# Order of the first projections: by weight rows instead of keys first, values second

### What does this kernel compute?

```python
k = (encoder_hidden_states @ Wk + bk).reshape(b, se, NKV, HD).transpose(0, 2, 1, 3)   # 4 heads of 128
v = (encoder_hidden_states @ Wv + bv).reshape(b, se, NKV, HD).transpose(0, 2, 1, 3)
k = _rmsnorm(k, kn_w)
scores = jnp.einsum('bhsd,bhed->bhse', q, k) * scale   # + mask
probs = jax.nn.softmax(scores, axis=-1)
out = jnp.einsum('bhse,bhed->bhsd', probs, v)   # then @ Wo
```

### What was edited?

For the first two chunks the index n of a weight load (and of its cast and low part) now runs over the row half first: keys rows 0 to 127, values rows 0 to 127, keys rows 128 to 255, values rows 128 to 255. The matmuls follow the same order. The casts and low parts of the context's two halves stand between those of the weights. The fourth low part now stands before the first bias addition. Of the three filler calls' pairs (one after the first row half, two after the second) one is left, after the bias row's matmul. The load of the context's second half is issued after that of the bias row.

```diff
--- before.py
+++ after.py
@@ -355,7 +355,7 @@
         @block.sync
         def _(sp):
             def load_kv(n):
-                kv, c = divmod(n, KC)
+                c, kv = divmod(n, 2)
                 cols = slice(kv * NKV * HD, (kv + 1) * NKV * HD)
                 sp.dma_start(w_raw[:, c, cols], a["w_kv"][c * P:(c + 1) * P, cols]).then_inc(wk_in[n], 16)
 
@@ -504,25 +504,31 @@
                 act.copy(chi[:, j], ctx_raw[:, j]).then_inc(c_hi, 1)
 
             def weights_high(n):
-                kv, c = divmod(n, KC)
+                c, kv = divmod(n, 2)
                 cols = slice(kv * NKV * HD, (kv + 1) * NKV * HD)
                 act.wait_ge(wk_in[n], 16)
                 act.copy(whi[:, c, cols], w_raw[:, c, cols]).then_inc(w_hi, 1)
 
 
-            for c in range(KC):
+            def first_context(c):
                 act.dma_start(ctx_raw[:, 0, c], a["ctxT"][:, 0, c]).then_inc(ctx0_in[c], 16)
+
+            def first_context_high(c):
+                act.wait_ge(ctx0_in[c], 16)
+                act.copy(chi[:, 0, c], ctx_raw[:, 0, c]).then_inc(c_hi, 1)
+
+            first_context(0)
             act.dma_start(bk_row[:1, :], a["L0_bk"]).then_inc(bk_in, 16)
+            first_context(1)
             act.dma_start(ident[:, :], a["ident"]).then_inc(id_in, 16)
             weights_high(0)
-            for c in range(KC):
-                act.wait_ge(ctx0_in[c], 16)
-                act.copy(chi[:, 0, c], ctx_raw[:, 0, c]).then_inc(c_hi, 1)
+            first_context_high(0)
             weights_high(1)
+            first_context_high(1)
             weights_high(2)
+            weights_high(3)
             act.wait_ge(bk_spread, 1)
             act.copy(bk[:CH, :], ps[4][:CH, :]).then_inc(bk_ready, 1)
-            weights_high(3)
             ctx_high(1)
 
             def keys_high(c):
@@ -776,10 +782,10 @@
 
             pe.wait_ge(ones_set, 1)
             keep_clock(WARM, 7, ones[:, :])
-            for kv in range(2):
-                for kc in range(KC):
+            for kc in range(KC):
+                for kv in range(2):
                     for m, (t, w) in enumerate(THREE(chi, clo, whi, wlo)):
-                        pe.wait_ge((w_hi, w_lo, w_hi)[m], KC * kv + kc + 1)
+                        pe.wait_ge((w_hi, w_lo, w_hi)[m], 2 * kc + kv + 1)
                         if kv == 0:
                             pe.wait_ge((c_hi, c_hi, c_lo)[m], kc + 1)
                         for c in range(2):
@@ -788,12 +794,10 @@
                                            start=kc == 0 and m == 0, stop=kc == KC - 1 and m == 2)
                             if kc == KC - 1 and m == 2:
                                 mm.then_inc((k_done, v_done)[kv], 1)
-                    if kv == 0 and kc == 0:
-                        keep_clock(1, 7, ones[:, :])
+                    if kc == 0 and kv == 1:
                         pe.wait_ge(bk_in, 16)
                         pe.matmul(ps[4][:CH, :], ones[:1, :CH], bk_row[:1, :], start=True, stop=True).then_inc(bk_spread, 1)
-                    elif kv == 0:
-                        keep_clock(2, 7, ones[:, :])
+                        keep_clock(1, 7, ones[:, :])
             for c in range(2, NC):
                 project(0, c)
                 if c >= SLOTS:
@@ -1159,18 +1163,21 @@
                 dve.tensor_tensor(clo[:, j], ctx_raw[:, j], chi[:, j].bitcast(F32), ALU.subtract).then_inc(c_lo, 1)
 
             def weights_low(n):
-                kv, c = divmod(n, KC)
+                c, kv = divmod(n, 2)
                 dve.wait_ge(w_hi, n + 1)
                 cols = slice(kv * NKV * HD, (kv + 1) * NKV * HD)
                 dve.tensor_tensor(wlo[:, c, cols], w_raw[:, c, cols], whi[:, c, cols].bitcast(F32), ALU.subtract).then_inc(w_lo, 1)
 
 
             dve.memset(ones[:, :], 1.0).then_inc(ones_set, 1)
-            weights_low(0)
-            for c in range(KC):
+            def first_context_low(c):
                 dve.wait_ge(c_hi, c + 1)
                 dve.tensor_tensor(clo[:, 0, c], ctx_raw[:, 0, c], chi[:, 0, c].bitcast(F32), ALU.subtract).then_inc(c_lo, 1)
+
+            weights_low(0)
+            first_context_low(0)
             weights_low(1)
+            first_context_low(1)
 
             def keys_low(c):
                 dve.wait_ge(kt_hi, c + 1)
@@ -1191,9 +1198,9 @@
                 dve.tensor_tensor(ktok[:CH, c % SLOTS, :], ps[c % 2][:CH, :], bk[:CH, :], ALU.add).then_inc(k_biased, 1)
 
             weights_low(2)
+            weights_low(3)
             dve.wait_ge(bk_ready, 1)
             bias_keys(0)
-            weights_low(3)
             bias_keys(1)
             ctx_low(1)
             for c in range(NC):
```

### Where does the old version spend its time?

The page is one execution under the profiler, slowest core; times in us unless marked ns, Lnnn a source line. Parts: engine busy times, 40 slices in busy tenths (PEclk is TensorE's granted clock), DMA queues, the critical chain, the costliest instruction groups (busy, mean ns, idle before and its releaser), DMA issues.

```text
span 177.5 us, 3927 instructions; the slowest of 8 cores (176.6 to 177.5 us)
## 1 busy us (share of the span) xinstructions
PE 173.1 (98%) x1601; PEld 137.6 (78%) x1601; DVE 119.3 (67%) x335; ACT 92.1 (52%) x146; POOL 39.9 (23%) x45
## 2 busy tenths in 40 slices
PE   7999999999999999999999999999999999999994
PEld 7678876487877798997999887888788864237993
DVE  0496887789999996849863176865788566796000
ACT  3484465378984699590972424743698701002220
POOL 0007987738860090000400020001000002000000
DMA  6799999800000293699818999929400049700000
GB/s 149 189 295 324 307 339 244 200 17 2 4 0 0 66 270 142 203 292 279 288 66 185 304 278 302 279 66 237 90 4 4 4 135 268 279 0 0 4 0 17
DMA packets 14387, 27.19 MB, mean 153 GB/s; under 512 B 767, under 2 KB 11441, under 8 KB 13346
## 3 DMA queue, kind: packets, MB, share of 16 engines
q1 hardware_dynamic: 13866, 26.59, 51.5%
q10 hardware_dynamic: 504, 0.35, 1.0%
HBM read 26.88 MB, written 0.06 MB: 152 GB/s over the span
## 4 chain that ended last, share of the span: by engine, by line
PE 88%; DMA 5%; ACT 4%; DVE 1%; issue 1%; SPq 0%
PE psum L722 16%; PE psum L772 10%; PE psum L1109 6%; PE psum L1083 6%; PE psum L1008 5%; PE psum L904 5%; PE psum L704 5%; PE psum L825 5%; DMA wo<-in_L_Wo 5%; PE psum L918 5%; PE psum L1022 4%; PE psum L786 3%; PE psum L836 3%; PE psum L734 3%; PE psum L745 2%; PE psum L1094 2%
## 5 line engine op out<-in xcount | busy, mean ns | idle before, releaser
L473 POOL TENSOR_TENSOR k_r<-k_var,minus_half 125x4 f32<-125x4 f32 x12 | 14.1, 1175 | 19.4 <-DVE k_var L1210 19.3
L772 PE MATMUL psum<-kT_hi_lo,qT_hi 128*112 128x500 f32 x48 | 16.5, 401 | 0.3 <-issue 0.2
L722 PE MATMUL psum<-w_hi,ctx_hi 128*125 128x512 f32 x40 | 16.7, 417 | 0.0
L1254 DVE CUSTOM_DVE_ANT_0 probs<-psum,mask 112x500 f32<-112x500 f32 x24 | 15.7, 674 | 0.4 <-issue 0.4
L722 PE MATMUL psum<-w_lo,ctx_hi 128*125 128x512 f32 x40 | 15.8, 395 | 0.0
L722 PE MATMUL psum<-w_hi,ctx_lo 128*125 128x512 f32 x40 | 15.8, 394 | 0.0
L825 PE MATMUL psum<-probsT,v 125*128 125x224 f32 x64 | 14.3, 357 | 0.0
L558 ACT ACTIVATE k_sq<-k_tok 125x512 f32<-125x512 f32 x12 | 7.5, 632 | 12.1 <-DVE k_tok L1191 12.1
L590 ACT ACTIVATE probs<-probs,s_neg_max 112x1500 f32<-112x1500 f32 x8 | 12.3, 1546 | 2.3 <-DVE s_neg_max L1259 2.3
L488 POOL TENSOR_SCALAR f_w_raw<-f_w_raw,w_scale 128x2048 f32<-128x2048 f32 x3 | 6.7, 2234 | 30.3 <-DVE w_scale L1184 30.3
L596 ACT COPY probsT<-psum 125x448 f32<-125x448 f32 x13 | 6.6, 530 | 13.2 <-PE psum L836 13.2
(11 more groups left out here) (250 smaller groups left out, 403.5 us busy)
## 6 DMA issues: line engine op xcount, KB each, us to landing
e_w<-in_e_w SPq DMA_DIRECT2D x5, 1024.0 KB, 9.5
e_w<-in_e_w SPq DMA_DIRECT2D x6, 768.0 KB, 13.0
wq<-in_L_Wq SPq DMA_DIRECT2D x1, 2048.0 KB, 15.5
wo<-in_L_Wo SPq DMA_DIRECT2D x4, 512.0 KB, 8.3
e_b<-in_e_b SPq DMA_DIRECT2D x2, 748.0 KB, 9.1
e_w<-in_e_w SPq DMA_DIRECT2D x2, 640.0 KB, 12.5
ctx_raw<-in_ctxT SPq DMA_DIRECT2D x5, 250.0 KB, 9.3
w_raw<-in_w_kv SPq DMA_DIRECT2D x4, 256.0 KB, 6.6
```

Of the source, the lines that this page charges most:

```text
L473: pool.tensor_tensor(r, kvar[:, c % SLOTS, :], mhalf[:CH, 0:NKV], ALU.pow).then_inc(kr_ready, 1)
L722: mm = pe.matmul(ps[2 * kv + c % 2][:CH, :], t[:, c // PC, kc, c % PC * CH:(c % PC + 1) * CH], w[:, kc, kv * NKV * HD:(kv + 1) * NKV * HD] ...
L772: mm = pe.matmul(ps[m % 3][:TT, 0:SB], qq[:, 2 * u:2 * u + 2, :].rearrange("p h s -> p (h s)"), kT[:, u // 2, part, n * SB:(n + 1) * SB], ...
L1254: dve.tensor_tensor_reduce(out=probs[:TT, u % 4, n * SB:(n + 1) * SB], in0=ps[m % 3][:TT, 0:SB], in1=mask[:TT, n * SB:(n + 1) * SB], scale ...
```

### What were the times without the change?

| what | value |
|---|---|
| median of 3 runs | 179.72 us (179.33 to 179.92) |
| profiled execution, its own time | 179.56 us |
| its span, slowest core | 177.5 us (176.6 to 177.5 over the cores) |
| TensorE matmul busy | 173.2 us, 98% of the span |
| VectorE / ScalarE / GpSimd busy | 119.3 / 92.2 / 39.9 us |
| granted TensorE clock | 0.999 to 1.000 on each core |
| chain that ended last | PE 96%, DVE 1%, ACT 1% |

### Did it help?

The kernel needs nearly the same time, 0.39% more.

The changed kernel takes 1.0039 times the time of the kernel before (95% interval 1.0026 to 1.0053), which on 179.6 us is 0.7 us more, about 180.3 us. The median of the 11 executions that are left is 180.04 us against 179.59 us before, 0.45 us more.

What follows compares the result with a forecast made beforehand. TensorE was taken as the limit; its early gain of 0.45 to 0.6 us would be used up by the first chunk's late serial chain, leaving +0.5 us: 180.2 us forecast, range 179.3 to 181.0 us.

Steps and rivals of the forecast that it cites:

- TensorE is the limit: First 14 us and further on: the chain of waits holds only TensorE work, so early loss or gain reaches the end almost whole.
- Fewer fillers and waits: TensorE before the third chunk: two filler pairs go, 0.22 us each, matmul order perhaps 0.17 us; gain 0.45 to 0.6 us.
- TensorE may wait up to 0.6 us for the value weights: First chunks: TensorE wants value weights at about 7.2 us; if cast no earlier than 7.30 us, up to 0.6 us more.
- First bias addition at 11.65 to 11.8 us: First chunk's keys finish behind six value matmuls, at 11.8 instead of 10.48 us; bias addition at about 11.65 instead of 10.36.
- The low part of the second context piece at 12.86 us: Before the third chunk: it runs 12.86 to 13.53 us, while TensorE would want it at about 12.8, a first wait.
- From bias addition to the end of GpSimd's product 4.89 us: First chunk's serial chain: 5.49 less 0.60 us for a moved low part, ending at 16.55 us.
- a sum of +0.5 us: At the first transposes: ready at about 16.6 instead of 16.09 us, slack 0.24 us, TensorE's gain used up; net 0.5 us slower.
- The strongest way out: First chunk's chain finds unseen slack, 0.6 us of TensorE time comes through, kernel takes 179.1 us; chance of faster 0.15.

### Why was the prediction right?

Foretold were 180.2 us (179.3 to 181.0), a hair slower. Measured was a ratio of 1.0039 (1.0026 to 1.0053), about 180.3 us.

**The main cause.** The first key chunk is finished late, because six value matmuls stand ahead of its second half: its bias addition starts 5.77 us after TensorE's first real matmul instead of 4.48 us (medians of cores 0 to 3), 1.3 us later. Its way to the transposes (bias addition, square, sum, GpSimd's root and product) is serial. By its matmul rows TensorE loses 0.57 us at the third chunk, waiting for VectorE's queue behind the late bias additions, and 0.24 us from there to the first transposes, 0.12 us of it waiting for GpSimd's product. Of these 0.8 us the shorter TensorE work gives back 0.5, and 0.3 us are left. The kernel before with all its loads and matmuls in the old order, but the first keys released only after those six value matmuls and the fourth low part put ahead of their bias addition, lost the 0.8 us without the gain: its first transposes came 11.25 us after the first real matmul, against 10.44 us before and 10.72 us in the changed kernel, and its spans were 0.6 to 0.7 us above before. That shows the loss without the change's order of loads and matmuls.

**Point by point.**

- *TensorE is the limit, so what is lost early reaches the end.* Right. In the traced executions the changed kernel is 0.7 us late at the first transposes and 0.76 us late at VectorE's last instruction, 159 us further on.
- *Fewer fillers and waits save 0.45 to 0.6 us of TensorE time by the third chunk.* Right where nothing held TensorE up. In the two kernels without a wait at the third chunk (the low part of the second context piece computed ahead of the bias additions; the first chunk's matmuls drawn ahead) that chunk started 7.11 and 7.10 us after the first real matmul on the quickest core, against 7.60 us before, so 0.5 us. In the median of cores 0 to 3 the first of them saved only 0.3 us (7.36 against 7.66 us), since on some cores the first matmuls were held up, as the next point tells.
- *TensorE may wait up to 0.6 us for the value weights.* On one core of eight. They were cast at 5.79 us (median of 8 cores), not at 7.30 us. In the changed kernel the first twelve matmuls took 2.94 to 2.97 us to the bias row's matmul on five cores and 3.33 to 3.70 us on three. Only one of the three waited for the value weights' low part, 0.4 us (ended at 7.12 us, next matmuls at 7.18 us); on the other two the first pair of matmuls took 1.0 us instead of 0.54 us, before any value weights were needed, and why stays open.
- *First bias addition at 11.65 to 11.8 us.* Measured 11.77 us (median of 8 cores, 10.13 before), but TensorE's first real matmul was 0.3 us late in that trace. In one later trace of a kernel that is the same up to this point the addition came at 11.22 us, against 11.81 us in the changed kernel (medians of cores 0 to 3).
- *The low part of the second context piece at 12.86 us makes a first wait of TensorE.* Right: 12.98 us, and 0.57 us lost by matmul starts (0.41 us in the profile's bracket).
- *From bias addition to the end of GpSimd's product 4.89 us, so transposes at 16.6 us instead of 16.09, and a sum of +0.5 us.* The chain is right: 4.90 us on the slowest core (11.69 to 16.59 us), and the transposes started 0.05 us behind it. The comparison is not: 16.09 us was the start of a weight load, which ran 0.23 us ahead of its matmul (16.32 us). The slack was 0.4 us and not 0.24, and from matmul to matmul the same working gives +0.3 us, which is what the traces show when counted from the first real matmul (10.72 against 10.44 us). That the sum of +0.5 us came so close to the measured 0.45 us is in part luck.
- *The strongest way out, that slack hides the chain and the kernel takes 179.1 us.* It did not come. With the first chunk's matmuls and VectorE work drawn ahead, both waits went, the transposes came 0.44 us ahead of before, and still the last instruction was 0.6 us late: a third wait, at the third transposes, took over (0.95 us). So the TensorE time saved by the new order is not to be had by removing the two waits alone.

**What the sum does not hold.** The first weights' load landed 0.3 us later in the profiled execution of the changed kernel than before (first real matmul 5.69 against 5.38 us, medians of 8 cores), and 5.29 to 5.43 us in later kernels with the same loads. So the 0.7 us at the transposes in that trace are some 0.3 us of order and 0.4 us of the moment at which the first matmuls got going. Between the medians of all executions at full clock lie 0.45 us; 0.15 us of them stay open. The ratio's 0.7 us, and with them the 180.3 us so near the forecast of 180.2, are pulled up by three of eleven executions at 181.0 to 181.6 us. In the one of them that was traced, the slowest core's last VectorE instruction started as on the others, and the 1.3 us more lay behind it. Whether that has to do with the change was not tried.

**The loads.** That the loads land later in the new order was the rival explanation. Putting the second context half ahead of the bias row again made the value weights' cast later (6.74 us instead of 5.79) and the spans longer by 0.4 us. The Trainium skill, DMA: Bandwidth & Descriptors, section "Issuing engines are not separate DMA queues", says that transfers started by different engines run on the same 16 DMA engines and interleave. By that rule a load put forward on ScalarE's queue takes transfer time from one on SyncE's, and the trace agrees: the context half was cast 0.94 us sooner and the value weights 0.95 us later. In the changed kernel itself no wait at the third chunk or the transposes ended with a load; on all eight cores the third chunk's ended with VectorE's low part. The order of the four weight loads was not varied, so a small share of it is not ruled out.

### What carries over to other kernels?

When an order of matmuls is turned round, look at which result comes out later and how long and serial its way is to the next instruction of the limiting engine; here 0.4 us of slack and a chain shorter by 0.6 us stood against 1.3 us of delay, and 0.5 us of saved matmul time went into waiting. Read slack and delay from the rows of the same kind, matmuls against matmuls: a weight load ran 0.23 us ahead of its matmul when it waited for nothing, and together with it when it waited. An in-order queue makes it worse: work that is ready (a low part of data long there) should not stand behind work that waits for the late result. And a wait that is removed is worth only the distance to the next one: of three kernels that took a wait away, one ended level with the kernel before by its last VectorE instruction (and 0.2 us above it in mean span), and two 0.6 and 1.1 us behind it.

### What did the runs show of the hardware?

A VectorE subtraction of two operands in SBUF (128 x 500, float32) took 0.67 us, and 1.52 to 1.54 us on all eight cores when it was issued 0.05 us after the start of a GpSimd product of 1.05 us; where it was issued 0.13 us before the product, it kept its 0.67 us and the product took 1.43 us. The Trainium skill, SBUF — State Buffer, section "Who interferes with whom", says that a VectorE instruction with two SBUF inputs contends with a GpSimd instruction that reads SBUF, and in its summary of rules for kernel authors that the one issued second is blocked until the first finishes. The trace agrees to within 0.15 us: the product ended at 20.51 us, and the subtraction 0.52 us behind it at 21.03 us, where 0.67 us would follow from the rule. With the first chunk's work drawn ahead the product had come forward by 0.54 us (19.46 instead of 20.00 us) and the subtraction by only 0.36 us (19.51 instead of 19.87 us), so their order turned round, which changed which of the two engines paid, and put the cost on the one that TensorE was waiting for.
